# Local attention on one core: V projected in front of queries and keys, the output transposed behind them, masks ahead of the output projection

## The chip, the cores and the metric

The kernel runs on one NeuronCore of a Trainium2 chip. The metric is the device time of one execution, in microseconds; less is better. The engines are TensorE (matmuls and transpositions), VectorE, ScalarE, GpSimd and SyncE, which issues most DMAs. Each engine works through its own queue in order and waits for the others by semaphores that the code names.

## The reference

Two parts follow each other. The first, an attention over the whole sequence, is not touched here. The second is a feed-forward part of two layers, each of which is windowed attention with 8 heads of 64 and then a gated hidden layer. Its attention, cut to what matters:

```python
h = shift_token(x)
q, k, v = split(h @ wqkv)                 # 3 x 512 columns
q = l2norm(q) * qs;  k = l2norm(k) * ksc
q, k = rotary_xpos(q, k)
# windows of 64 tokens; each looks at itself and at the window before it
sim = einsum('bhwid,bhwjd->bhwij', bq * 8, bk)
sim = where(mask, -max, sim)              # causal, and no farther back than 64
out = einsum('bhwij,bhwjd->bhwid', softmax(sim), bv)
x = x + out @ wo
```

There are 4 x 1024 tokens of width 128.

## The kernel before

The tokens are worked on in tiles of 128: 8 for each of 4 batches, 32 per layer. One call of `step(b, t, end)` on each engine does a piece of several tiles at once, as a software pipeline written out by hand: it projects queries and keys of tile t+4, projects V of t+3, transposes queries and keys and forms the scores of t+2, transposes the probabilities of t+1 and multiplies them with V, and transposes, projects and stores the output of t. The order of the lines in `step` is the order on the engine's queue.

The names that the prediction uses:

- PSUM has eight banks. 0 and 1 (`BQ`) hold projected queries and keys, 2 (`BV`) projected V and later the output projection, 3 and 4 (`BT`) the transposed queries and keys and later the product with V, 5 and 6 (`BS`) the scores, 7 (`BP`) transposed probabilities, one half of the heads at a time, and before the change also the transposed output.
- VectorE: `rc` and `rs` are the two parts of the rotation, `qkn` the normalized queries and keys, `X` the sum of output projection and input, `nmx` the negated maxima of the scores (two instructions, four heads each), `ss` the sums of squares, `oinv` and `on` the division that makes the attention's output. `late` issues them as `nmx`, `ss`, `oinv`, `on`.
- ScalarE: copies out of PSUM into `qT`, `kT`, `oT`, `pT` (twice, for the two halves of the heads) and `VB`; the squares `sq`; the exponentials into `prb`; every fourth step a rounded copy `hT_main` of four tiles of input.
- TensorE: `project` (three matmuls of 512 columns: L1337, L1338, L1339), the transpositions of the output (L1397), of queries and keys (L1413) and of the probabilities (L1346), the output projection (L1433), the masks added into the scores' banks by a matmul with the identity (L1364), the scores (L1370) and the product with V (L1467). Masks and scores work on four 64x64 parts of the array, the product with V on two of 128x64, everything else on the whole array.
- GpSimd: `qkr`, the sum of `rc` and `rs`, and `rn`, the inverse norms from `ss`.

Banks are handed on by semaphores: the transpositions of queries and keys wait for `qkn_r` and for `on_r`, since banks 3 and 4 hold the product with V until `on` has read it; those of the output wait for `on_r` as well.

```python
pe.wait_ge(qkn_r, cnt(b, j, 1, 1))
if due(cnt(b, j - 1)):
    pe.wait_ge(on_r, cnt(b, j - 1))
```

With j = t+2 this asks for the `on` of tile t, the same that the output's transpositions ask for.

Of the kernel before, what the change touches and what calls it, by code (L numbers as in the profile page):

```python
# [13 lines left out]
P = 128  # L14
B, T, D = 4, 1024, 128
NT = T // P
# [926 lines left out]
def ffn(nc, block, sem, counted, sb, ps, XS, hT, ident, identb, centre, mean1, mhalf, masksb, wqkv_main, wqkv_rest, wo,  # L943
# [140 lines left out]
    def due(v):  # L1084

        return not isinstance(v, int) or v > FIRST
# [23 lines left out]
    def layer(l):  # L1110
# [68 lines left out]
        @block.scalar  # L1179
        def _(act):  # L1180
            def shifted_main(b, t):

                g = tile(b, t) // TC
                act.wait_ge(hs_r[g % 2], FIRST + 32 * (g // 2 + 1))
                if due(cnt(b, t - TC)):
                    act.wait_ge(qk_mm, cnt(b, t - TC))
                    act.wait_ge(v_mm, cnt(b, t - TC))
                nc.scalar.activation(hT_main[:, g % 2, :], hT[:, g % 2, :], ACT.Copy).then_inc(hm_r, 1)

            def keep_pT(b, j, f):  # L1190
# [12 lines left out]

            def step(b, t, end):
                if l == 0 and t == -3:
                    act.wait_ge(ini, 4)
                if l == 0 and t == -1:
                    act.wait_ge(ini, 5)
                j = t + 5
                if j % TC == 0 and j < end:  # L1210
                    shifted_main(b, j)
                if t >= 0:
                    act.wait_ge(ot_mm, cnt(b, t, 1, 1))
                    nc.scalar.activation(oT[:], ps[:, BP, :].rearrange("p (m n) -> p m n", n=P), ACT.Copy).then_inc(ot_r, 1)  # L1214
                j = t + 2
                if 0 <= j < end:
                    qp = ps[:, BT, :].rearrange("p (h n) -> p h n", n=P)
                    kp = ps[:, BT + 1, :].rearrange("p (h s n) -> p h s n", s=2, n=W)
                    act.wait_ge(tq_mm, cnt(b, j, 1, 1))
                    nc.scalar.activation(qT[:], qp, ACT.Copy).then_inc(qT_r, 1)  # L1220
                    act.wait_ge(tk_mm, cnt(b, j, 1, 1))
                    nc.scalar.activation(kT[:, :, j % 2:4:2, :], kp, ACT.Copy).then_inc(kT_r, 1)
                j = t + 1
                if 0 <= j < end:
                    keep_pT(b, j, 0)
                j = t + 4
                if 0 <= j < end:
                    act.wait_ge(rc_r, cnt(b, j, 1, 1))
                    act.wait_ge(rs_r, cnt(b, j, 2, 2))
                    if due(cnt(b, j)):  # L1230
                        act.wait_ge(ssr, cnt(b, j))
                    nc.scalar.activation(sq[:], ps[:, BQ:BQ + 2, :], ACT.Square).then_inc(sq_r, 1)  # L1232
                j = t + 1
                if 0 <= j < end:
                    keep_pT(b, j, 1)
                j = t + 3
                if 0 <= j < end:
                    act.wait_ge(v_mm, cnt(b, j, 1, 1))
                    if due(cnt(b, j - 2, 2)):
                        act.wait_ge(pv_mm, cnt(b, j - 2, 2))  # L1240
                    v = ps[:, BV, :].rearrange("p (h d) -> p h d", h=H)
                    nc.scalar.activation(VB[:, j % 4, :, 0:DH], v, ACT.Copy).then_inc(v_r, 1)
                j = t + 2
                if 0 <= j < end:
                    exps(b, j)

            loops(act, "act", step)
# [83 lines left out]
        def _(pe):  # L1331
            def project(j, bank, m):
# [5 lines left out]
                nc.tensor.matmul(ps[:, bank, :], main, wqkv_rest[:, l, w], start=False, stop=False)  # L1338
                return nc.tensor.matmul(ps[:, bank, :], main, wqkv_main[:, l, w], start=False, stop=True)  # L1339

            def transpose_probs(b, j, f):
                pe.wait_ge(e_r, cnt(b, j, 2, f + 1))
                if due(cnt(b, j, 2, f)):
                    pe.wait_ge(pt_r, cnt(b, j, 2, f))
                for h in range(4):
                    last = nc.tensor.transpose(ps[:, BP, h * P:(h + 1) * P], prb[:, j % 2, 4 * f + h, :], ident[:])  # L1346
                last.then_inc(pt_mm, 1)

            def scores_ready(b, j):

                pe.wait_ge(qT_r, cnt(b, j, 1, 1))
                pe.wait_ge(kT_r, cnt(b, j, 1, 1))
                if due(cnt(b, j, 2)):
                    pe.wait_ge(e_r, cnt(b, j, 2))

            def scores(b, j):

                own, was = j % 2, 1 - j % 2
                keys = (slice(own, 3 + was, 2 + was - own), slice(own, 4, 2))
                half = (slice(0, W), slice(W, P))  # L1360
                for w in range(2):
                    for f in range(2):
                        mask = masksb[half[f], 0 if j % NT == 0 else 1, w, :]
                        nc.tensor.matmul(ps[half[w], BS + f, :].rearrange("p (h n) -> p h n", n=P),  # L1364
                                         identb[half[f], half[f]], mask.unsqueeze(1).to_broadcast([W, 4, P]),
                                         start=True, stop=False, skip_group_check=True)
                for h in range(4):
                    for w in range(2):
                        for f in range(2):
# [5 lines left out]
            def step(b, t, end):  # L1375
                j = t + 4
                if 0 <= j < end:
# [12 lines left out]
                    for m in range(2):  # L1390
                        last = project(j, BQ + m, m)
                    last.then_inc(qk_mm, 1)
                if t >= 0:
                    pe.wait_ge(on_r, cnt(b, t, 1, 1))
                    pe.wait_ge(pt_r, cnt(b, t, 2, 2))
                    for m in range(INNER // P):
                        last = nc.tensor.transpose(ps[:, BP, m * P:(m + 1) * P], on[:, 2 * m:2 * m + 2, :].rearrange("p h d -> p (h d)"), ident[:])  # L1397
                    last.then_inc(ot_mm, 1)
                j = t + 2
                if 0 <= j < end:  # L1400
                    pe.wait_ge(qkn_r, cnt(b, j, 1, 1))
# [12 lines left out]
                                                       qkn[:, j % 2, qk, hp * P:(hp + 1) * P], ident[:])  # L1414
                        last.then_inc(done, 1)
                if t >= 0:
                    pe.wait_ge(ot_r, cnt(b, t, 1, 1))
                elif due(cnt(b, t)):
                    pe.wait_ge(ot_r, cnt(b, t))
                j = t + 1  # L1420
                if 0 <= j < end:
                    if t == -1:
                        pe.wait_ge(x_r, FIRST + (l + 1) * B * NC)
                    transpose_probs(b, j, 0)
                if t >= 0:
                    if due(cnt(b, min(t + 3, end))):
                        pe.wait_ge(v_r, cnt(b, min(t + 3, end)))
                    if due(cnt(b, t)):
                        pe.wait_ge(x1_r, cnt(b, t))
                    for m in range(INNER // P):  # L1430
                        if m == INNER // P - 1 and t + 2 < end:
                            scores_ready(b, t + 2)
# [3 lines left out]
                j = t + 2  # L1436
                if 0 <= j < end:
                    if t < 0:
                        scores_ready(b, j)
                    scores(b, j)  # L1440
                j = t + 1
                if 0 <= j < end:
                    transpose_probs(b, j, 1)
                j = t + 3
                if 0 <= j < end:
                    if due(cnt(b, max(t + 1, 0))):
                        pe.wait_ge(x1_r, cnt(b, max(t + 1, 0)))
                    if due(cnt(b, j)):
                        pe.wait_ge(v_r, cnt(b, j))
                    if l == 0 and t == -3:  # L1450
                        pe.wait_ge(exp_r, FIRST + B * NT)
                        pe.wait_ge(gs_r, FIRST + 4 * B)
                    project(j, BV, 2).then_inc(v_mm, 1)
                j = t + 1
                if 0 <= j < end:
                    pe.wait_ge(v_r, cnt(b, j, 1, 1))
# [6 lines left out]
                    for f in range(2):  # L1463
                        pe.wait_ge(pt_r, cnt(b, j, 2, f + 1))
                        for h in range(4):
                            for w, val in ((0, VA), (1, VB)):
                                last = nc.tensor.matmul(ps[w * W:(w + 1) * W, BT + f, h * (DH + 1):(h + 1) * (DH + 1)],  # L1467
                                                        pT[:, 4 * f + h, w * W:(w + 1) * W], val[:, j % 4, 2 * h + f, :],
                                                        start=True, stop=True)
                        last.then_inc(pv_mm, 1)  # L1470

            loops(pe, "pe", step)

# [308 lines left out]
```

## Time and profile before

| what | value |
|---|---|
| median of 3 runs | 953.98 us (952.45 to 954.03) |
| the profiled execution's own time | 957.23 us |
| its span, first to last instruction | 955.4 us |
| mean granted TensorE clock | 0.971 |
| TensorE matmuls, busy | 867.7 us (91%) |
| VectorE, busy | 707.0 us (74%) |
| ScalarE, busy | 609.7 us (64%) |
| GpSimd, busy | 552.2 us (58%) |

The busy times are means over stages with different limits. The ends of matmuls are modelled by the profiler, and each overlaps the next, so that the distance from start to start tells what a matmul costs and a busy TensorE is not yet a TensorE at its limit.

### The profile page before, as it was taken

The page shows a single profiled execution, that of the slowest core. Times are in us where ns is not written, and L with a number is a line of the kernel's source. Part 1 is how long each engine was busy: PE and PEld are TensorE (multiplying, and loading weights), DVE is VectorE, ACT ScalarE, POOL GpSimd, SP SyncE. Part 2 cuts the span into 40 slices and gives each one's busy share as a digit, 9 for nine tenths or more (in the row PEclk, how much of TensorE's full clock was granted, in tenths as well). Part 3 has the DMA queues.
Part 4 walks back from the last instruction along what each step waited for, and adds up shares of the span by engine and source line. Part 5 has one row for each costly group of instructions (what it writes and reads, how often), then busy time and mean ns, then how long its engine had stood idle before and what let it go on. Part 6 is the DMA issues. An engine that isn't in the chain of part 4 may idle for free.

```text
span 955.4 us, 21625 instructions
## 1 busy us (share of the span) xinstructions
PE 867.7 (91%) x8575; PEld 702.2 (73%) x8575; DVE 707.0 (74%) x1082; ACT 609.7 (64%) x1342; POOL 552.2 (58%) x303
## 2 busy tenths in 40 slices
PE   5899999998999999999879987999999999789872
PEld 4787877776888888888666765888888888656551
DVE  5657566658999999999625559899999999335775
ACT  2243443444788888887757746888887888656550
POOL 3615455517777767776406567767776776126663
PEclk9799999999999999999989999999999999989996
DMA  7200100101212221211100001221222111100001
GB/s 244 59 1 23 34 24 1 23 1 34 46 36 46 46 47 35 47 36 36 35 1 17 7 1 45 47 46 35 46 46 47 36 36 36 24 1 1 22 23 44
DMA packets 28852, 33.77 MB, mean 35 GB/s; under 512 B 6312, under 2 KB 17490, under 8 KB 28498
## 3 DMA queue, kind: packets, MB, share of 16 engines
q1 hardware_dynamic: 26866, 29.91, 13.0%
q10 hardware_dynamic: 1888, 2.49, 0.8%
q8 instruction: 70, 1.15, 0.5%
q14 instruction: 28, 0.23, 0.1%
HBM read 9.05 MB, written 2.10 MB: 12 GB/s over the span
## 4 chain that ended last, share of the span: by engine, by line
PE 76%; DVE 11%; issue 4%; ACT 4%; POOL 3%; DMA 0%; POOLq 0%; ACTq 0%; DVEq 0%
PE ps L1346 7%; PE ps L1467 6%; PE ps L1433 6%; PE ps L1413 6%; PE ps L1370 5%; PE ps L1337 5%; PE ps L1339 4%; PE ps L1338 4%; PE ps L1397 3%; PE ps L1693 3%; PE ps L1689 3%; PE ps L1690 2%; PE ps L1364 2%; PE ps L824 2%; PE ps L1723 2%
## 5 line engine op out<-in xcount | busy, mean ns | idle before, releaser
L1173 POOL TENSOR_TENSOR qkr<-rc,rs 128x1024 f32<-128x1024 f32 x64 | 152.2, 2379 | 114.7 <-DVE qkn L1291 113.0
L1175 POOL TENSOR_TENSOR rn<-ss,mhalf 128x16 f32<-128x16 f32 x64 | 186.3, 2911 | 28.2 <-DVE ss L1313 27.2
L1200 ACT ACTIVATE prb<-ps,nmx 128x128 f32<-128x128 f32 x512 | 138.7, 390 | 1.0 <-DVE nmx L1262 0.9
L1192 ACT ACTIVATE pT<-ps 128x512 f32<-128x512 f32 x128 | 77.8, 608 | 68.9 <-PE ps L1346 68.9
L1277 DVE TENSOR_TENSOR rc<-ps,tcos 128x1024 f32<-128x1024 f32 x64 | 78.3, 1224 | 27.1 <-PE ps L1339 26.9
L1337 PE MATMUL ps<-wqkv_main,hT_rest 128*128 128x512 f32 x192 | 88.3, 460 | 4.1 <-ACT sq L1232 4.1
L1262 DVE TENSOR_REDUCE nmx<-ps 128x4 f32<-128x512 f32 x128 | 82.2, 684 | 11.7 <-PE ps L1370 11.7
L1291 DVE TENSOR_TENSOR qkn<-qkr,rn 128x1024 f32<-128x1024 f32 x64 | 85.7, 1338 | 5.9 <-POOL rn L1175 5.8
L1346 PE MATMUL ps<-ident,prb 128*128 128x128 f32 x512 | 84.6, 289 | 2.4 <-ACT oT L1214 1.4
L1467 PEld LDWEIGHTS ps<-VA,pT 128*64 128x64 f32 x1024 | 65.0, 138 | 23.2 <-issue 22.6
L1283 DVE TENSOR_TENSOR rs<-ps,tsin 128x512 f32<-128x512 f32 x128 | 81.8, 681 | 0.0
L1310 DVE TENSOR_REDUCE ss<-sq 128x16 f32<-128x1024 f32 x64 | 77.3, 1208 | 1.2 <-ACT sq L1232 1.1
L1339 PE MATMUL ps<-wqkv_main,hT_main 128*128 128x512 f32 x192 | 76.9, 401 | 0.0
L1232 ACT ACTIVATE sq<-ps 128x1024 f32<-128x1024 f32 x64 | 65.8, 1028 | 17.4 <-DVE rs L1283 15.2
L1338 PE MATMUL ps<-wqkv_rest,hT_main 128*128 128x512 f32 x192 | 76.6, 399 | 0.0
L1541 POOL TENSOR_TENSOR hrs<-hvar,mhalf 128x4 f32<-128x4 f32 x16 | 16.2, 1009 | 103.3 <-DVE hvar L1639 103.3
L1467 PE MATMUL ps<-VA,pT 128*64 128x65 f32 x1024 | 74.3, 225 | 0.2
L1467 PE MATMUL ps<-VB,pT 128*64 128x65 f32 x1024 | 74.3, 225 | 0.0
L1433 PE MATMUL ps<-oT,wo 128*128 128x128 f32 x512 | 69.9, 281 | 2.2 <-ACT oT L1214 2.2
L458 ACT ACTIVATE prob<-ps,nmax 128x128 f32<-128x128 f32 (+7 forms) x32 | 23.7, 741 | 73.3 <-DVE nmax L569 73.3
L1413 PE MATMUL ps<-ident,qkn 128*128 128x128 f32 x512 | 68.7, 279 | 0.0
L1346 PEld LDWEIGHTS ps<-ident,prb 128*128 128x128 f32 x512 | 55.5, 143 | 17.3 <-issue 11.9
(199 smaller groups left out, 2249.4 us busy)
## 6 DMA issues: line engine op xcount, KB each, us to landing
VA<-VB SPq DMA_DIRECT2D x128, 130.0 KB, 2.3
hT<-XS SPq DMA_DIRECT2D x32, 128.0 KB, 2.3
out<-VB SPq DMA_DIRECT2D x8, 256.0 KB, 2.3
XS<-in_L_ffn_wqkv SPq DMA_DIRECT2D x2, 768.0 KB, 4.3
xin<-in_L_attn_x SPq DMA_DIRECT2D x3, 512.0 KB, 3.9
rel_q<-in_c_rel ACTq DMA_DIRECT2D x1, 1024.0 KB, 7.7
XS<-in_c_rot SPq DMA_DIRECT2D x1, 1024.0 KB
w<-in_L_ffn_w SPq DMA_DIRECT2D x1, 682.0 KB
```

The costliest lines, as they stand in the source:

```text
L1173: nc.gpsimd.tensor_tensor(qkr[:], rc[:], rs[:], ALU.add).then_inc(add_r, 1)
L1175: nc.gpsimd.tensor_tensor(rn16[:, j % 2, :], ss16[:, j % 2, :], mhalf[:], ALU.pow).then_inc(rn_r, 1)
L1200: last = nc.scalar.activation(prb[:, j % 2, k, :], ps[:, BS + f, h * P:(h + 1) * P], ACT.Exp, bias=nmx[:, k:k + 1])
L1262: nc.vector.tensor_reduce(nmx[:, 4 * f:4 * f + 4], ps[:, BS + f, :].rearrange("p (h n) -> p h n", n=P), AX.X, ALU.max, negate=True).then_i ...
L1291: nc.vector.tensor_tensor(qkn[:, j % 2].rearrange("p a (h d) -> p (a h) d", h=H), qkr[:].rearrange("p a (h d) -> p (a h) d", h=H), rn16[:, ...
L1337: nc.tensor.matmul(ps[:, bank, :], rest, wqkv_main[:, l, w], start=True, stop=False)
L1338: nc.tensor.matmul(ps[:, bank, :], main, wqkv_rest[:, l, w], start=False, stop=False)
L1339: return nc.tensor.matmul(ps[:, bank, :], main, wqkv_main[:, l, w], start=False, stop=True)
L1346: last = nc.tensor.transpose(ps[:, BP, h * P:(h + 1) * P], prb[:, j % 2, 4 * f + h, :], ident[:])
L1413: last = nc.tensor.transpose(ps[:, BT + qk, hp * P:(hp + 1) * P], qkn[:, j % 2, qk, hp * P:(hp + 1) * P], ident[:])
L1433: last = nc.tensor.matmul(ps[:, BV, 0:P], wo[:, l, m, :], oT[:, m, :], start=(m == 0), stop=(m == INNER // P - 1))
L1467: last = nc.tensor.matmul(ps[w * W:(w + 1) * W, BT + f, h * (DH + 1):(h + 1) * (DH + 1)], pT[:, 4 * f + h, w * W:(w + 1) * W], val[:, j % ...
```

## The change

On TensorE the pieces of `step` are put in another order, and on ScalarE the copies follow it.

- The transpositions of queries and keys come directly behind their projection, and the output's transpositions behind those. The latter write bank 2 instead of bank 7, and so wait until V has been copied out of it.
- The masks become a function of their own and are issued ahead of the output projection; the scores are issued behind the second half of the transposed probabilities instead of ahead of it.
- V of tile t+3 is projected behind the product with V, at the end of the step, so that on the queue it stands directly in front of the next step's queries and keys.
- ScalarE copies V at the head of the next step (tile t+2 there), then queries, output, keys, and both halves of the probabilities one after the other; the squares follow behind them. VectorE's, GpSimd's and SyncE's code stays as it is.

The diff, cut:

```diff
@@ ScalarE, step @@
+                j = t + 2
+                if 0 <= j < end:
+                    act.wait_ge(v_mm, cnt(b, j, 1, 1))
...
+                    nc.scalar.activation(VB[:, j % 4, :, 0:DH], v, ACT.Copy).then_inc(v_r, 1)
...
                 if t >= 0:
                     act.wait_ge(ot_mm, cnt(b, t, 1, 1))
-                    nc.scalar.activation(oT[:], ps[:, BP, :].rearrange("p (m n) -> p m n", n=P), ACT.Copy).then_inc(ot_r, 1)
+                    nc.scalar.activation(oT[:], ps[:, BV, :].rearrange("p (m n) -> p m n", n=P), ACT.Copy).then_inc(ot_r, 1)
...
                     keep_pT(b, j, 0)
+                    keep_pT(b, j, 1)
...
@@ TensorE, step @@
-                if t >= 0:
-                    pe.wait_ge(on_r, cnt(b, t, 1, 1))
-                    pe.wait_ge(pt_r, cnt(b, t, 2, 2))
-                    for m in range(INNER // P):
-                        last = nc.tensor.transpose(ps[:, BP, m * P:(m + 1) * P], on[:, 2 * m:2 * m + 2, :].rearrange("p h d -> p (h d)"), ident[:])
-                    last.then_inc(ot_mm, 1)
...
                 if t >= 0:
-                    pe.wait_ge(ot_r, cnt(b, t, 1, 1))
-                elif due(cnt(b, t)):
-                    pe.wait_ge(ot_r, cnt(b, t))
+                    pe.wait_ge(on_r, cnt(b, t, 1, 1))
+                    pe.wait_ge(v_r, cnt(b, min(t + 3, end)))
+                    for m in range(INNER // P):
+                        last = nc.tensor.transpose(ps[:, BV, m * P:(m + 1) * P], on[:, 2 * m:2 * m + 2, :].rearrange("p h d -> p (h d)"), ident[:])
+                    last.then_inc(ot_mm, 1)
...
                     transpose_probs(b, j, 0)
+                j = t + 2
+                if 0 <= j < end:
+                    masks(b, j)
                 if t >= 0:
...
+                    pe.wait_ge(ot_r, cnt(b, t, 1, 1))
                     for m in range(INNER // P):
...
                     last.then_inc(wo_mm, 1)
+                j = t + 1
+                if 0 <= j < end:
+                    transpose_probs(b, j, 1)
                 j = t + 2
                 if 0 <= j < end:
...
                     scores(b, j)
-                j = t + 1
-                if 0 <= j < end:
-                    transpose_probs(b, j, 1)
```

The block that projects V of t+3 moves unchanged from here to the end of TensorE's `step`.

TensorE's queue in a full step before, from the last matmul of the projected keys to the first product with V:

```order
L1339 MATMUL ps<-wqkv_main,hT_main 128x512
L1397 MATMUL ps<-ident,on 128x128 x4
L1413 MATMUL ps<-ident,qkn 128x128 x8
L1346 MATMUL ps<-ident,prb 128x128 x4
L1433 MATMUL ps<-oT,wo 128x128 x4
L1364 MATMUL ps<-masksb,identb 64x512 x4
L1370 MATMUL ps<-kT,qT 64x128 x16
L1346 MATMUL ps<-ident,prb 128x128 x4
L1337 MATMUL ps<-wqkv_main,hT_rest 128x512
L1338 MATMUL ps<-wqkv_rest,hT_main 128x512
L1339 MATMUL ps<-wqkv_main,hT_main 128x512
L1467 MATMUL ps<-VA,pT 64x65
```

The same place on TensorE's queue in the changed kernel (the lines' numbers are its own):

```order
L1339 MATMUL ps<-wqkv_main,hT_main 128x512
L1408 MATMUL ps<-ident,qkn 128x128 x8
L1415 MATMUL ps<-ident,on 128x128 x4
L1348 MATMUL ps<-ident,prb 128x128 x4
L1358 MATMUL ps<-masksb,identb 64x512 x4
L1428 MATMUL ps<-oT,wo 128x128 x4
L1348 MATMUL ps<-ident,prb 128x128 x4
L1371 MATMUL ps<-kT,qT 64x128 x16
L1450 MATMUL ps<-VA,pT 64x65
```

Between the step's first transposition and the scores there now stand four transpositions of probabilities more, and masks and scores no longer follow each other. The three matmuls of V are gone from here.

ScalarE's queue in a full step before, from one copy of the output to the next:

```order
L1214 ACTIVATE oT<-ps 128x512
L1220 ACTIVATE qT<-ps 128x512
L1222 ACTIVATE kT<-ps 128x8x64
L1192 ACTIVATE pT<-ps 128x512
L1232 ACTIVATE sq<-ps 128x1024
L1192 ACTIVATE pT<-ps 128x512
L1242 ACTIVATE VB<-ps 128x8x64
L1200 ACTIVATE prb<-ps,nmx 128x128 x8
```

ScalarE's queue in a full step of the changed kernel, from the copy of V to the exponentials:

```order
L1218 ACTIVATE VB<-ps 128x8x64
L1223 ACTIVATE qT<-ps 128x512
L1226 ACTIVATE oT<-ps 128x512
L1231 ACTIVATE kT<-ps 128x8x64
L1192 ACTIVATE pT<-ps 128x512 x2
L1242 ACTIVATE sq<-ps 128x1024
L1200 ACTIVATE prb<-ps,nmx 128x128 x8
```

V's copy moved from ahead of the exponentials to the head of the step, the output's copy behind that of the queries, and the squares behind the second half of the probabilities.

## Rows read from the trace of the kernel before

**Rows 1.** Span and mean granted TensorE clock of the core.
```profile
core 0: 955.4 us, clock 0.971
```

**Rows 2.** Busy us (instructions) of each engine in three stretches: both attentions, what follows.
```profile
core 0: us, PE busy (x) PEld busy (x) DVE busy (x) ACT busy (x) POOL busy (x), PEclk, DMA share, GB/s
252.82:457.71 204.89, 204.89 (x2732) 172.75 (x2731) 188.09 (x287) 167.83 (x396) 145.10 (x59) 1.00 0.19 42
609.78:806.91 197.13, 197.13 (x2627) 166.09 (x2626) 181.11 (x275) 161.39 (x381) 139.81 (x57) 1.00 0.19 43
458.00:566.00 108.00, 96.60 (x680) 72.25 (x678) 50.00 (x82) 72.96 (x136) 45.78 (x36) 0.97 0.05 11
```

**Rows 3.** TensorE's timeline of one step: start us, us, engine, line, operation, tiles.
```profile
315.69 0.60 PE L1397 MATMUL ps<-ident,on 128*128 128x128 f32 x4
316.13 1.04 PE L1413 MATMUL ps<-ident,qkn 128*128 128x128 f32 x8
317.00 0.63 PE L1346 MATMUL ps<-ident,prb 128*128 128x128 f32 x4
317.47 1.06 PE L1433 MATMUL ps<-oT,wo 128*128 128x128 f32 x8
318.46 0.41 PE L1364 MATMUL ps<-masksb,identb 64*64 64x512 bf16 x4
318.70 1.04 PE L1370 MATMUL ps<-kT,qT 64*64 64x128 f32 x32
319.68 0.66 PE L1346 MATMUL ps<-ident,prb 128*128 128x128 f32 x4
...
320.96 0.27 PE L1467 MATMUL ps<-VA,pT 128*64 128x65 f32 x1
...
321.89 0.22 PE L1467 MATMUL ps<-VB,pT 128*64 128x65 f32 x1
322.04 0.50 PE L1337 MATMUL ps<-wqkv_main,hT_rest 128*128 128x512 f32 x1
...
323.54 0.60 PE L1397 MATMUL ps<-ident,on 128*128 128x128 f32 x4
```

**Rows 4.** VectorE's timeline of the same step; in brackets idle time and its end.
```profile
315.89 1.23 DVE L1277 TENSOR_TENSOR rc<-ps,tcos 128x1024 f32<-128x1024 f32 x1 [0.46 <-PE ps L1339]
...
319.82 1.29 DVE L1262 TENSOR_REDUCE nmx<-ps 128x4 f32<-128x512 f32 x2 [0.17 <-PE ps L1370]
321.03 1.21 DVE L1310 TENSOR_REDUCE ss<-sq 128x16 f32<-128x1024 f32 x1
...
322.59 0.69 DVE L1321 TENSOR_TENSOR on<-ps,oinv 128x512 f32<-128x512 f32 x1
```

**Rows 5.** ScalarE's timeline of the same step.
```profile
316.33 0.60 ACT L1214 ACTIVATE oT<-ps 128x512 f32<-128x512 f32 x1 [0.45 <-PE ps L1397]
316.83 0.59 ACT L1220 ACTIVATE qT<-ps 128x512 f32<-128x512 f32 x1
317.30 0.61 ACT L1222 ACTIVATE kT<-ps 128x512 f32<-128x512 f32 x1
317.78 0.62 ACT L1192 ACTIVATE pT<-ps 128x512 f32<-128x512 f32 x1
318.40 1.02 ACT L1232 ACTIVATE sq<-ps 128x1024 f32<-128x1024 f32 x1
...
321.56 2.17 ACT L1200 ACTIVATE prb<-ps,nmx 128x128 f32<-128x128 f32 x8
```

**Rows 6.** Timeline of one of the longer steps, weight loads (PEld) included.
```profile
299.87 0.60 PE L1397 MATMUL ps<-ident,on 128*128 128x128 f32 x4
...
304.23 1.27 DVE L1262 TENSOR_REDUCE nmx<-ps 128x4 f32<-128x512 f32 x2
...
306.99 0.69 DVE L1321 TENSOR_TENSOR on<-ps,oinv 128x512 f32<-128x512 f32 x1
...
307.73 0.47 PEld L1397 LDWEIGHTS ps<-ident,on 128*128 128x128 f32 x4 [0.16 <-DVE on L1321]
307.85 0.60 PE L1397 MATMUL ps<-ident,on 128*128 128x128 f32 x4
```

More of the change, by code:

```diff
@@ L1211, in step @@
                     shifted_main(b, j)
-                if t >= 0:
-                    act.wait_ge(ot_mm, cnt(b, t, 1, 1))
-                    nc.scalar.activation(oT[:], ps[:, BP, :].rearrange("p (m n) -> p m n", n=P), ACT.Copy).then_inc(ot_r, 1)
+                j = t + 2
+                if 0 <= j < end:
+                    act.wait_ge(v_mm, cnt(b, j, 1, 1))
+                    if due(cnt(b, j - 2, 2)):
+                        act.wait_ge(pv_mm, cnt(b, j - 2, 2))
+                    v = ps[:, BV, :].rearrange("p (h d) -> p h d", h=H)
+                    nc.scalar.activation(VB[:, j % 4, :, 0:DH], v, ACT.Copy).then_inc(v_r, 1)
                 j = t + 2
@@ L1217, in step @@
                     qp = ps[:, BT, :].rearrange("p (h n) -> p h n", n=P)
-                    kp = ps[:, BT + 1, :].rearrange("p (h s n) -> p h s n", s=2, n=W)
                     act.wait_ge(tq_mm, cnt(b, j, 1, 1))
                     nc.scalar.activation(qT[:], qp, ACT.Copy).then_inc(qT_r, 1)
+                if t >= 0:
+                    act.wait_ge(ot_mm, cnt(b, t, 1, 1))
+                    nc.scalar.activation(oT[:], ps[:, BV, :].rearrange("p (m n) -> p m n", n=P), ACT.Copy).then_inc(ot_r, 1)
+                j = t + 2
+                if 0 <= j < end:
+                    kp = ps[:, BT + 1, :].rearrange("p (h s n) -> p h s n", s=2, n=W)
                     act.wait_ge(tk_mm, cnt(b, j, 1, 1))
@@ L1232, in step @@
                     nc.scalar.activation(sq[:], ps[:, BQ:BQ + 2, :], ACT.Square).then_inc(sq_r, 1)
-                j = t + 1
-                if 0 <= j < end:
[L1235 to L1242, printed above, removed]
                 j = t + 2
@@ L1339, in project @@
                 return nc.tensor.matmul(ps[:, bank, :], main, wqkv_main[:, l, w], start=False, stop=True)
+            half = (slice(0, W), slice(W, P))
             def transpose_probs(b, j, f):
@@ L1347, in transpose_probs, with masks @@
                 last.then_inc(pt_mm, 1)
-            def scores_ready(b, j):
-                pe.wait_ge(qT_r, cnt(b, j, 1, 1))
-                pe.wait_ge(kT_r, cnt(b, j, 1, 1))
+            def masks(b, j):
                 if due(cnt(b, j, 2)):
                     pe.wait_ge(e_r, cnt(b, j, 2))
[L1356 to L1360, printed above, removed]
                 for w in range(2):
@@ L1366, in scores @@
                                          start=True, stop=False, skip_group_check=True)
+            def scores(b, j):
+                own, was = j % 2, 1 - j % 2
+                keys = (slice(own, 3 + was, 2 + was - own), slice(own, 4, 2))
+                pe.wait_ge(qT_r, cnt(b, j, 1, 1))
+                pe.wait_ge(kT_r, cnt(b, j, 1, 1))
                 for h in range(4):
@@ L1392, in step @@
                     last.then_inc(qk_mm, 1)
-                if t >= 0:
-                    pe.wait_ge(on_r, cnt(b, t, 1, 1))
-                    pe.wait_ge(pt_r, cnt(b, t, 2, 2))
-                    for m in range(INNER // P):
-                        last = nc.tensor.transpose(ps[:, BP, m * P:(m + 1) * P], on[:, 2 * m:2 * m + 2, :].rearrange("p h d -> p (h d)"), ident[:])
-                    last.then_inc(ot_mm, 1)
                 j = t + 2
@@ L1424, in step @@
                     transpose_probs(b, j, 0)
+                j = t + 2
+                if 0 <= j < end:
+                    masks(b, j)
                 if t >= 0:
[L1426 to L1429, printed above, removed]
+                    pe.wait_ge(ot_r, cnt(b, t, 1, 1))
                     for m in range(INNER // P):
-                        if m == INNER // P - 1 and t + 2 < end:
-                            scores_ready(b, t + 2)
                         last = nc.tensor.matmul(ps[:, BV, 0:P], wo[:, l, m, :], oT[:, m, :],
@@ L1435, in step @@
                     last.then_inc(wo_mm, 1)
[L1436 to L1440, printed above, removed]
                 j = t + 1
@@ L1443, in step @@
                     transpose_probs(b, j, 1)
-                j = t + 3
+                j = t + 2
                 if 0 <= j < end:
[L1446 to L1453, printed above, removed]
+                    scores(b, j)
                 j = t + 1
@@ L1470, in step @@
                         last.then_inc(pv_mm, 1)
+                j = t + 3
+                if 0 <= j < end:
+                    if due(cnt(b, max(t + 1, 0))):
+                        pe.wait_ge(x1_r, cnt(b, max(t + 1, 0)))
+                    if due(cnt(b, j)):
+                        pe.wait_ge(v_r, cnt(b, j))
+                    if l == 0 and t == -3:
+                        pe.wait_ge(exp_r, FIRST + B * NT)
+                        pe.wait_ge(gs_r, FIRST + 4 * B)
+                    project(j, BV, 2).then_inc(v_mm, 1)
             loops(pe, "pe", step)
```

## The prediction

> **What bounds the kernel now.** I read the span and the windows first. The two attention stretches of [rows 2] hold 26 and 25 whole steps: VectorE issues 11 instructions in a step, and 287 and 275 of them are counted there. So a step takes 204.89 / 26 = 7.88 us, and the 56 full steps of both layers, 441 us, are nearly half of the 955.4 us of [rows 1]. In these stretches TensorE is busy all the time at a granted clock of 1.00 (the 2.4 GHz level), VectorE for 188.09 of 204.89 us. Outside the attention of the second part the diff touches nothing.
>
> Busy matmuls may still hide waits, so I then read one step in order of time. [rows 3] show TensorE from one transposition of the output to the next: 323.54 - 315.69 = 7.85 us, with no hole that a wait would leave. The small delays stand where the array changes how it is split. The masks (64x64 tiles) begin 0.99 us after the output projection, whose 8 passes take 0.11 each (a transposition in four takes 0.44, 316.13 - 315.69): 0.10 is lost.
>
> VectorE's rows [rows 4] show the second bound. It reduces the maxima as soon as the scores end (318.70 + 1.04 = 319.74; `nmx` starts at 319.82, 0.08 later). Behind them on its queue stand `ss` and then `on`, which ends at 322.59 + 0.69 = 323.28, 3.46 after `nmx` began. TensorE's next step opens with work that waits for `on`. So scores, maxima, sums of squares, `on`, transpositions and scores again form a ring. Its slack can be read: a released TensorE needs 0.17 us (in [rows 6] `on` ends at 307.68, and the first matmul comes at 307.85), and here 323.54 - 323.28 = 0.26 passes. That leaves 0.09. The longer steps say the same. There `nmx` starts 4.36 us after the step's first transposition and not 4.13, 0.23 later, and the step takes 7.98 us, 0.13 more. So the slack is **0.10 us**: how much later the scores may come before the step grows, one for one.
>
> **The change, part by part.** No instruction is added or removed, nor is one made larger. What counts is where the scores come to stand in the ring.
>
> *Transpositions swapped.* Queries and keys (8) now come before the output (4). `tq` waits for `on` too, as the reader sees in its code, so the ring still closes at the first transposition. All twelve together take 317.00 - 315.69 = 1.31 in either order [rows 3].
>
> *Probabilities, first half.* 317.47 - 317.00 = 0.47, ending at 1.78.
>
> *Masks ahead of the output projection.* 0.10 for the new split, so they begin at 1.88. Before, scores of the same split followed 0.24 later [rows 3]; now the whole-array output projection follows. No row shows masks followed by it. Below, it costs 0.24, as into the scores. Above, it waits until the masks end as whole-array work does behind the scores: that begins at 319.68, 0.06 before the scores' end, so 0.41 - 0.06 = 0.35. I take 0.35, since the change of split is what the two have in common: start at 2.23. Its 8 passes take 0.89, to 3.12. (It also waits for the whole output copy, which by the sums below is through at 1.51 + 0.60; released 0.17 later it starts at 2.28, and nothing changes.)
>
> The Trainium skill, TensorEngine Tiling (Array Packing), Tiling Modes, says that a change of tiling mode drains the engine. The trace agrees: at three such changes in [rows 3] the new work starts just before the modelled end of the old (318.46 against 318.53, 319.68 against 319.74, 322.04 against 322.11), each time 0.06 to 0.07, while an unchanged mode overlaps by 0.16 (316.13 against 316.29). By that page the masks alone in front of whole-array work pay a drain of their own, which speaks against this edit and against the faster rival below.
>
> *Probabilities, second half, moved ahead of the scores.* They share bank 7 with the first half and must wait until ScalarE has copied it. Before, output projection, masks and scores (319.68 - 317.47 = 2.21) covered that copy. Now only masks and output projection do. ScalarE goes through query copy, output copy, key copy, first-half copy [rows 5]. The output's transpositions now start at 317.00 - 316.13 = 0.87 and end 0.60 later, at 1.47. ScalarE starts 0.04 behind such an end (316.29 to 316.33), at 1.51. Output copy 0.50, key copy 0.48, first-half copy 0.62: 3.11. TensorE released 0.17 later: **3.28**, 0.16 behind the 3.12 above. The four transpositions take 0.44 and the change of split 0.10: the scores begin at 3.82. Before they began at 318.70 - 315.69 = 3.01. They are **0.81 late**, of which 0.10 is slack. The step becomes 7.85 + 0.71 = 8.56. Cross-check round the ring: 3.82 + 1.04 + 0.08 + 3.46 + 0.17 = 8.57.
>
> *V behind its product.* The three matmuls of V leave the ring and fill TensorE while VectorE is still at `on`. By its own sum TensorE would need, in the new order, 1.31 + 0.47 + 0.10 + 0.35 + 0.89 + 0.44 + 0.10 for the part above, 0.98 for the scores up to the next split, 1.08 for the value products, 1.50 for queries and keys with the split ahead of them, and for V half of the rest of that, 0.70 [rows 3]: 7.92 us. It then waits some 0.64 us for `on` in each step. The move gains nothing while the ring is longer, and costs nothing either.
>
> *Copies and helpers.* V's copy now opens ScalarE's step. The maxima start at 3.82 + 1.04 + 0.08 = 4.94; the exponentials follow half of them (0.69 later, half of 1.29 and a latency) and take 2.17 [rows 5], to about 7.9. V's copy, a bank like the output's 0.60, ends before the next step at 8.56, and the output's transpositions, which need its bank, come 0.87 later still. The squares now stand behind the second-half copy: 3.28 + 0.60 + 0.04, then 0.60, then 1.02 give 5.54, and VectorE wants them when the maxima are through, at 4.94 + 1.21 = 6.15 [rows 4]. GpSimd's two instructions shift with `ss`; the normalization that uses them stands on VectorE's queue just ahead of its new wait for the scores, so lateness there is absorbed. V's transfer into the second buffer is issued later in the step than before, but its reader stands more than a step away. None of these is on the path.
>
> *Sum.* 8.56 - 7.88 = 0.68 per step. Each layer has 28 steps with a full ring. The first of each comes out of an empty pipeline, so I count 54: 54 x 0.68 = 37 us. The profiled execution of 957.23 us becomes 994; against the median of the runs shown (953.98, 0.3% less) that is **991 us**.
>
> *Bounds.* All are told, like the rivals, on the base of the median. The least that the moved transpositions can cost is their 0.44 alone, with free splits and an early copy: 0.44 - 0.10 + 7.85 - 7.88 = 0.31 per step, 17 us, 971. Without the wait for the copy, the scores start at 3.12 + 0.54 = 3.66: 0.52 per step, 28 us, 982. At the top, a further 0.06 at another split and 0.7 in four steps near the layers' ends, which run between the hidden layer's matmuls, give 0.74 x 54 + 3 = 43 us, 997.
>
> **The rivals.**
>
> *TensorE stays the bound.* Were the ring slacker than I read it, the step would be the 7.92 us above: +0.04 x 54 = 2 us, 956. For it speaks that TensorE has no hole now; against it, that the longer steps already give 0.13 for 0.23 of lateness. It decides if the scores come no more than 0.10 late. Chance 0.08.
>
> *Faster.* Nine projections in one piece, and no change of split at the masks: without the 0.10 ahead of them and with 0.24 behind them, TensorE needs 7.92 - 0.21 = 7.71, which is 0.17 less per step, 9 us: 945. It has the same point of decision, 0.10 us of lateness, and the drains seen in [rows 3] stand against it. Chance 0.06.
>
> *Slower by the clock.* TensorE idle for 7% of a step might lower its granted clock. In the stretch behind the first attention TensorE is busy for 96.60 of 108.00 us and the clock is 0.97 [rows 2]. At 0.97 the 4.9 us of TensorE's work in the ring grow by 0.15: +8 us, 999. Against it: a step's hole is some 0.6 us, and that stretch lost no more than 0.03 with 11.4 us of holes. Chance 0.07.
>
> **How the numbers follow.** The ring, at its bounds of 971 to 997, has 0.79. The range 969 to 999 takes in both bounds and reaches just to the case of the clock; what it leaves out is about 2 in 10. A measurement here tells about 0.2% from no change, 1.9 us. The faster rival and a small part of the second give faster 0.07; most of TensorE as the bound lies within or at the edge of 0.2%: same 0.05; slower 0.88.
>
> **What would show it.** Steps of about 8.56 us between two `rc`. TensorE idle by about half a microsecond ahead of the query transpositions, released by `on`. VectorE without its 0.46 us ahead of `rc` and with about 1 us of waiting for the scores ahead of `nmx`. The second-half transpositions 3.28 us after the step's first, released by the first-half copy; if they come at 3.1, 982 is nearer. I am wrong if `on` is ready when TensorE's projections end: then steps near 7.9 say that the ring had more slack, and steps far over 8.6 that something on ScalarE, which I count as covered, is not.

## The result, and the profile after

The changed kernel takes **994.22 us** (median of 4 runs, 993.97 to 994.40) against 953.98. Measured beside it, the kernel before took 954.00 (median of 4, 952.45 to 962.48); the ratio of the two is 1.040 [1.0363, 1.0436]. Forecast were 991, between 969 and 999. In the last of the comparisons below, one execution of either kernel took 2.1 ms; both are left out.

The span and the windows of the changed kernel, as [rows 1, 2] for the one before:

```profile
core 0: 992.5 us, clock 0.971
```

```profile
core 0: us, PE busy (x) PEld busy (x) DVE busy (x) ACT busy (x) POOL busy (x), PEclk, DMA share, GB/s
250.77:474.16 223.39, 215.79 (x2730) 174.69 (x2730) 191.88 (x287) 168.37 (x397) 144.79 (x59) 1.00 0.17 39
620.09:843.49 223.40, 215.86 (x2730) 174.71 (x2730) 191.87 (x287) 168.35 (x397) 144.84 (x59) 1.00 0.17 39
```

Both stretches hold 26 steps (287 instructions of VectorE, 11 a step), so a step takes 223.39 / 26 = 8.59 us where it took 7.88 in the mean (+0.71) and 7.85 in the step of [rows 3] (+0.74). For the first time TensorE has holes, 7.6 us in a stretch. The chain of work that ended last, by engine, before and then after, says the same in shares:

```profile
PE 76%; DVE 11%; issue 4%; ACT 4%; POOL 3%; DMA 0%; POOLq 0%; ACTq 0%; DVEq 0%
```

```profile
PE 57%; DVE 30%; issue 5%; ACT 3%; POOL 3%; DMA 0%; POOLq 0%; ACTq 0%; DVEq 0%
```

The 52 steps between these bounds cost 52 x 0.712 = 37.0 us, which is nearly the whole growth of the span (992.5 - 955.4 = 37.1). The rest cancels there: the layers' first steps, the gap between the layers and the tail are 2.5 us longer, and the first part, which the change doesn't touch, was 2.4 us shorter in this execution (first rotation at 206.28 instead of 208.69). Against the median, which isn't tied to that one long first part, the 2.5 show: 37 + 2.5 is 39.5 of the 40.2 us.

One step on TensorE, as [rows 3] (start us, us, engine, line, operation, tiles; in brackets idle time and what ended it):

```profile
328.33 1.06 PE L1408 MATMUL ps<-ident,qkn 128*128 128x128 f32 x8 [0.31 <-DVE on L1321]
329.23 0.60 PE L1415 MATMUL ps<-ident,on 128*128 128x128 f32 x4
329.67 0.60 PE L1348 MATMUL ps<-ident,prb 128*128 128x128 f32 x4
330.20 0.41 PE L1358 MATMUL ps<-masksb,identb 64*64 64x512 bf16 x4
330.54 1.16 PE L1428 MATMUL ps<-oT,wo 128*128 128x128 f32 x8
331.59 0.63 PE L1348 MATMUL ps<-ident,prb 128*128 128x128 f32 x4
332.15 1.10 PE L1371 MATMUL ps<-kT,qT 64*64 64x128 f32 x32
...
336.93 1.06 PE L1408 MATMUL ps<-ident,qkn 128*128 128x128 f32 x8 [0.29 <-DVE on L1321]
```

The same step on VectorE, as [rows 4]:

```profile
328.10 1.22 DVE L1277 TENSOR_TENSOR rc<-ps,tcos 128x1024 f32<-128x1024 f32 x1
...
333.32 1.29 DVE L1262 TENSOR_REDUCE nmx<-ps 128x4 f32<-128x512 f32 x2 [1.29 <-PE ps L1371]
334.52 1.21 DVE L1310 TENSOR_REDUCE ss<-sq 128x16 f32<-128x1024 f32 x1
...
336.09 0.69 DVE L1321 TENSOR_TENSOR on<-ps,oinv 128x512 f32<-128x512 f32 x1
336.69 1.22 DVE L1277 TENSOR_TENSOR rc<-ps,tcos 128x1024 f32<-128x1024 f32 x1
```

And on ScalarE, as [rows 5]:

```profile
329.00 0.60 ACT L1223 ACTIVATE qT<-ps 128x512 f32<-128x512 f32 x1 [0.88 <-PE ps L1408]
329.87 0.60 ACT L1226 ACTIVATE oT<-ps 128x512 f32<-128x512 f32 x1 [0.28 <-PE ps L1415]
330.36 0.59 ACT L1231 ACTIVATE kT<-ps 128x512 f32<-128x512 f32 x1
330.84 0.60 ACT L1192 ACTIVATE pT<-ps 128x512 f32<-128x512 f32 x1
332.25 0.60 ACT L1192 ACTIVATE pT<-ps 128x512 f32<-128x512 f32 x1 [0.81 <-PE ps L1348]
332.75 1.02 ACT L1242 ACTIVATE sq<-ps 128x1024 f32<-128x1024 f32 x1
334.04 2.19 ACT L1200 ACTIVATE prb<-ps,nmx 128x128 f32<-128x128 f32 x8 [0.28 <-DVE nmx L1262]
```

TensorE begins its step when `on` comes. The scores start 332.15 - 328.33 = 3.82 after it (3.01 before), VectorE waits 1.29 us for them, and 0.46 us of idle time ahead of `rc` are gone. From `nmx` to the end of `on`, 336.09 + 0.69 = 336.78, are 3.46, as before. TensorE follows 0.15 later: the ring is closed.

### The profile page after: what moved, and what is told of

Same layout as the page of the kernel before. It is cut to its first block, busy times and chain, and to the rows that moved or that the text cites. A ratio compares the mean times of both kernels' runs of the same rounds, so it can differ in the third digit from the quotient of the medians.

```text
span 992.5 us, 21559 instructions
## 1 busy us (share of the span) xinstructions
PE 892.2 (90%) x8575; PEld 705.4 (71%) x8575; DVE 714.3 (72%) x1082; ACT 611.5 (62%) x1342; POOL 551.9 (56%) x303
## 4 chain that ended last, share of the span: by engine, by line
PE 57%; DVE 30%; issue 5%; ACT 3%; POOL 3%; DMA 0%; POOLq 0%; ACTq 0%; DVEq 0%
DVE nmx L1262 8%; DVE ss L1310 7%; PE ps L1428 7%; PE ps L1371 7%; PE ps L1408 6%; PE ps L1348 6%; DVE on L1321 4%; PE ps L1415 3%; PE ps L1686 3%; PE ps L1682 2%; PE ps L1683 2%; PE ps L1358 2%; PE ps L824 2%; PE ps L1716 2%; POOL rn L1175 1%
## 5 line engine op out<-in xcount | busy, mean ns | idle before, releaser
L1291 DVE TENSOR_TENSOR qkn<-qkr,rn 128x1024 f32<-128x1024 f32 x64 | 92.5, 1445 | 6.1 <-POOL rn L1175 6.0
L1408 PEld LDWEIGHTS ps<-ident,qkn 128*128 128x128 f32 x512 | 56.8, 144 | 46.0 <-issue 45.5
L1337 PE MATMUL ps<-wqkv_main,hT_rest 128*128 128x512 f32 x192 | 83.5, 435 | 4.2 <-ACT sq L1242 4.2
L1348 PE MATMUL ps<-ident,prb 128*128 128x128 f32 x512 | 80.5, 281 | 2.6 <-ACT pT L1192 2.6
L1428 PE MATMUL ps<-oT,wo 128*128 128x128 f32 x512 | 76.0, 293 | 2.2 <-ACT oT L1226 2.2
L1428 PEld LDWEIGHTS ps<-oT,wo 128*128 128x128 f32 x512 | 63.6, 195 | 16.8 <-ACT oT L1226 16.8
```

Of the source, the lines that this page charges most:

```text
L1291: nc.vector.tensor_tensor(qkn[:, j % 2].rearrange("p a (h d) -> p (a h) d", h=H), qkr[:].rearrange("p a (h d) -> p (a h) d", h=H), rn16[:, ...
L1337: nc.tensor.matmul(ps[:, bank, :], rest, wqkv_main[:, l, w], start=True, stop=False)
L1408: last = nc.tensor.transpose(ps[:, BT + qk, hp * P:(hp + 1) * P], qkn[:, j % 2, qk, hp * P:(hp + 1) * P], ident[:])
```

## The experiments

The theory is the ring: the scores come later, and everything on VectorE behind them, with `on` as the last, then holds TensorE's next step. The rivals are TensorE's own work in the new order (changes of the array's split, holes, clock), V's place, and the masks. Each ratio is to the kernel before as it was measured beside that run: medians of 956.53 us for the first four, 956.99 for the next three, 956.75 for the last.

**The moved transpositions alone.** In the kernel before, only the second-half transpositions go ahead of the scores.

```diff
                     last.then_inc(wo_mm, 1)
+                j = t + 1
+                if 0 <= j < end:
+                    transpose_probs(b, j, 1)
...
                     scores(b, j)
-                j = t + 1
-                if 0 <= j < end:
-                    transpose_probs(b, j, 1)
```

> The kernel before with one part of the change alone: the second half of the transposed probabilities stands ahead of masks and scores; all else as before. Ring (scores, maxima, sums of squares, the division on, transpositions, scores): the transpositions wait for the first half's copy, which ends 2.71 us after the step's first transposition, and come at 2.88; the scores begin at 3.66 instead of 3.01, and of the 0.65 us the slack takes 0.10. Step 8.40 us, 54 x 0.52 = +28 us, about 982. TensorE's own work and its changes of split (rival): as many changes of split as before, nothing added, 954 to 956. V's place and bank (rival): untouched here, 954.

Measured: 988.43 us (986.37 to 993.08), ratio 1.0349 [1.0307, 1.0391], with steps of 8.335 us. TensorE and VectorE of this kernel in one step:

```profile
320.04 0.66 PE L1397 MATMUL ps<-ident,on 128*128 128x128 f32 x4
...
321.88 1.06 PE L1433 MATMUL ps<-oT,wo 128*128 128x128 f32 x8
322.94 0.63 PE L1346 MATMUL ps<-ident,prb 128*128 128x128 f32 x4
...
323.74 1.04 PE L1370 MATMUL ps<-kT,qT 64*64 64x128 f32 x32
...
327.95 0.39 PE L1339 MATMUL ps<-wqkv_main,hT_main 128*128 128x512 f32 x1
328.37 0.42 PEld L1397 LDWEIGHTS ps<-ident,on 128*128 128x128 f32 x4 [0.46 <-DVE on L1321]
```

```profile
324.86 1.29 DVE L1262 TENSOR_REDUCE nmx<-ps 128x4 f32<-128x512 f32 x2 [1.05 <-PE ps L1370]
...
327.63 0.69 DVE L1321 TENSOR_TENSOR on<-ps,oinv 128x512 f32<-128x512 f32 x1
```

The scores start 3.70 after the step's first transposition, 0.69 late, and the step grows from 7.85 to 8.335, by 0.485. This one edit makes the ring bind: TensorE's next step begins 0.42 after the start of the last projection (328.37 - 327.95), where 0.23 to 0.24 is the undisturbed distance (323.31 to 323.54 in the kernel before), and its weight load (PEld) waited for `on`. These 0.18 us hardly show as a hole, since the modelled end of the projection covers them. Another 0.17 of the growth stands behind the output projection, where the second half waits for the first-half copy (1.06 instead of the 0.89 of its 8 passes). The ring absorbs 0.69 - 0.485 = 0.20, more than the 0.10 of the prediction: `on` ended at 328.32 here and TensorE followed at 328.37, 0.05 later and not 0.17 as the prediction read in [rows 6].

The time lies above what the steps add (against their mean of 7.88 before, 52 x 0.455 = 24 us, 980 with the 956.53 beside it). Some 8 us more lie at the layers' edges by the medians, and more in the profiled execution, which at 993.08 was the longest of the four. Its first steps of the second layer, and then those of the kernel before, as windows (columns as above):

```profile
594.00:622.00 28.00, 23.78 (x255) 18.55 (x254) 21.46 (x31) 18.58 (x44) 19.77 (x9) 0.83 0.19 43
```

```profile
578.00:602.00 24.00, 20.07 (x255) 16.24 (x254) 21.47 (x31) 18.66 (x43) 18.50 (x9) 0.97 0.20 45
```

The same 255 matmuls take 28 us instead of 24, at a granted clock of 0.83 instead of 0.97. Why the clock was lower there wasn't found out; one execution of each doesn't tell whether the edit has a part in it.

**Scores first again.** In the changed kernel the scores go ahead of the second half, and V ahead of its product; the squares stand between the two copies of the probabilities.

```diff
                     last.then_inc(wo_mm, 1)
+                j = t + 2
+                if 0 <= j < end:
+                    scores(b, j)
                 j = t + 1
                 if 0 <= j < end:
                     transpose_probs(b, j, 1)
...
+                    project(j, BV, 2).then_inc(v_mm, 1)
```

> The changed kernel with the second half of the probabilities back behind the scores, and with what belongs to that place: V projected ahead of its product, the squares between the two copies. Swapped transpositions, the bank of V for the output and the masks ahead of the output projection stay. Ring: the scores begin at about 3.3 us, 0.29 later than before, of which 0.10 is slack: steps of 8.04 us, about 963. Changes of split (rival): one more of them than in the changed kernel, so 994 or more. V's place (rival): V is back too, so this run alone does not part it from the ring; the run with V alone put back does.

Measured: 973.55 us (969.80 to 975.42), ratio 1.0173 [1.0129, 1.0217], steps of 8.18. The window of the first layer's 26 steps:

```profile
252.96:465.60 212.64, 212.64 (x2732) 174.06 (x2731) 188.51 (x287) 165.49 (x396) 145.09 (x59) 1.00 0.18 41
```

TensorE is busy without a hole, and VectorE has its idle 0.47 us ahead of `rc` again: the ring is gone, and half of the loss with it. The number was a miss: I had followed the ring only, and not added up TensorE, whose array changes its split six times in this order (masks, output projection, scores, second half, product with V, projections) and four times before.

**V put back.** In the changed kernel, only the projection of V goes back ahead of its product.

```diff
                     scores(b, j)
+                j = t + 3
+                if 0 <= j < end:
...
+                    project(j, BV, 2).then_inc(v_mm, 1)
...
-                    project(j, BV, 2).then_inc(v_mm, 1)
```

> The changed kernel with only V put back in front of its product. Ring: V is not in it, and the product with V, 0.7 us later, still ends over half a microsecond before VectorE asks for it: no change, 994 within 2. V's place or bank (rival): if that were what costs, most of the 40 us come back, 954 to 975.

Measured: 996.60 us (993.99 to 999.41), ratio 1.0428 [1.0390, 1.0467], steps of 8.59 as in the changed kernel. V's place neither costs nor gives anything while the ring is the longer one.

**`on` ahead of `ss`.** In the changed kernel, VectorE divides before it sums the squares.

```diff
@@ VectorE, late @@
                     largest(b, j)
-                j = t + 4
...
-                    nc.vector.tensor_scalar(r, r, 1e-24, None, ALU.max).then_inc(ssr, 1)
...
                                             r.unsqueeze(3).to_broadcast([P, 2, 4, DH]), ALU.mult).then_inc(on_r, 1)
+                j = t + 4
...
+                    nc.vector.tensor_scalar(r, r, 1e-24, None, ALU.max).then_inc(ssr, 1)
```

> The changed kernel with VectorE's division (oinv, on) ahead of the sums of squares, nothing else. Ring: 1.32 us of it are cut out, and another limit takes over: the inverse norms on GpSimd now end about 0.7 us after VectorE asks for them, which gives steps of about 8.1 us, some 968; TensorE's own 7.92 is the floor, 958. If TensorE's splits or ScalarE's order of copies made the step (rivals), nothing moves: 994.

Measured: 969.70 us (966.26 to 971.90), ratio 1.0143 [1.0104, 1.0182]. TensorE's order is that of the changed kernel to the last instruction; shortening VectorE's part of the ring alone gives 25 us back. One step, from one transposition of the queries to the next, as a window, and the row on VectorE that now waits longest:

```profile
315.23:323.34 8.11, 8.11 (x106) 6.79 (x105) 7.27 (x12) 6.57 (x16) 5.30 (x2) 1.00 0.16 36
```

```profile
318.88 1.22 DVE L1291 TENSOR_TENSOR qkn<-qkr,rn 128x1024 f32<-128x1024 f32 x1 [0.77 <-POOL rn L1175]
```

TensorE has no hole left, and its next step follows the last projection at the undisturbed distance of 0.24 us: 8.11 us is what it needs in the new order without the wait for `on`. One step in four is longer (8.89 us between two `rc`, mean 8.18). VectorE waits 0.77 for GpSimd's norms, which follow the later `ss`; that comes out of its idle time.

**Masks back.** In the changed kernel, the masks stand directly ahead of the scores again.

```diff
-                j = t + 2
-                if 0 <= j < end:
-                    masks(b, j)
                 if t >= 0:
...
                     last.then_inc(wo_mm, 1)
...
+                    masks(b, j)
...
                     scores(b, j)
```

> The changed kernel with only the masks put back, directly ahead of the scores. Ring: the output projection then has nothing in front of it while ScalarE copies the output; that copy ends 2.11 us after the step's first transposition, so the projection starts at 2.26 and not 0.34 earlier than in the changed kernel, and the masks now stand between the second half of the probabilities and the scores: scores at 4.04 instead of 3.82, steps of 8.81 us, 994 + 54 x 0.22 = 1006. Changes of split (rival): the array changes its split once less in a step; if that were the cost, steps come down by 0.1 to 0.2 us, 983 to 989.

Measured: 1008.59 us (1004.15 to 1010.14), ratio 1.0516 [1.0466, 1.0566], steps of 8.78. TensorE and VectorE of this kernel:

```profile
326.18 1.16 PE L1425 MATMUL ps<-oT,wo 128*128 128x128 f32 x8 [0.25 <-ACT oT L1226]
327.25 0.63 PE L1348 MATMUL ps<-ident,prb 128*128 128x128 f32 x4
327.81 0.41 PE L1358 MATMUL ps<-masksb,identb 64*64 64x512 bf16 x4
```

```profile
329.17 1.29 DVE L1262 TENSOR_REDUCE nmx<-ps 128x4 f32<-128x512 f32 x2 [1.50 <-PE ps L1371]
```

The output projection now waits for its copy, and the masks' 0.24 come behind it. Where the change put them, ahead of the output projection, they fill that wait: 0.19 per step in its favour.

**The first-half copy early.** In the changed kernel, ScalarE copies the first half of the probabilities ahead of the keys.

```diff
+                j = t + 1
+                if 0 <= j < end:
+                    keep_pT(b, j, 0)
                 j = t + 2
...
-                    keep_pT(b, j, 0)
                     keep_pT(b, j, 1)
```

> The changed kernel with ScalarE copying the first half of the probabilities ahead of the keys. Ring: the second half then no longer waits for that copy, only for the output projection's end, which in the changed kernel's trace comes at 3.20 of its 3.26 us: 0.06 per step, 991. By the prediction's own sum (3.28 against 3.12) it would be 0.16, 985. ScalarE's order as the main cause (rival): most of the 40 us come back.

Measured: steps of 8.509, 0.083 less; the whole time, 994.71 us (988.57 to 996.31), ratio 1.0374 [1.0329, 1.0420], can't be told from the changed kernel's. So the wait for that copy was real and 0.08 long, where the prediction had 0.16.

**Another order.** TensorE: first half of the probabilities; the output, transposed into a bank of scores that is free by then; queries and keys; second half; output projection; masks; scores; product with V; V; queries and keys of the next tile. ScalarE's copies follow. Work that doesn't wait for `on` opens the step, and the split changes three times.

```diff
@@ TensorE, step @@
+                    transpose_probs(b, j, 0)
+                if t >= 0:
+                    pe.wait_ge(on_r, cnt(b, t, 1, 1))
+                    pe.wait_ge(e_r, cnt(b, min(t + 2, end), 2))
...
+                        last = nc.tensor.transpose(ps[:, BS, m * P:(m + 1) * P], on[:, 2 * m:2 * m + 2, :].rearrange("p h d -> p (h d)"), ident[:])
...
+                    transpose_probs(b, j, 1)
                 if t >= 0:
                     pe.wait_ge(ot_r, cnt(b, t, 1, 1))
+                    pe.wait_ge(v_r, cnt(b, min(t + 3, end)))
...
+                    masks(b, j)
...
                     scores(b, j)
```

> An order made for the ring. TensorE: first half of the probabilities (it does not need on), then the output's transpositions, into a bank of the scores that the exponentials have left, queries and keys, second half, output projection, masks, scores, product with V, V, queries and keys of the next step. ScalarE copies in that order. Masks, scores and the product with V follow each other, so the array leaves and takes up the whole-array mode once and not twice in a step. Ring: on is wanted 0.44 us after the step's first transposition and the scores come at about 3.4, which gives 7.73; TensorE's own sum is 7.7. Steps of 7.75 us, 54 x 0.13 = 7 us less than the kernel before: 947, between 940 and 954. If the chain of copies on ScalarE cannot keep up (V, probabilities, output, queries, keys): 8.0 or more, 960.

Measured: **944.03 us** (942.39 to 945.58), ratio to the kernel before 0.9857 [0.9825, 0.9889]: better than both. Steps take 7.67 us, every fourth 8.06, 7.76 in the mean. No run parts the two things that this order changes; but TensorE was dense before too, with slack left in the ring, so having one change of split less is the likelier source of the gain. TensorE and ScalarE, the latter in such a fourth step:

```profile
318.17 0.60 PE L1350 MATMUL ps<-ident,prb 128*128 128x128 f32 x4
318.61 0.60 PE L1405 MATMUL ps<-ident,on 128*128 128x128 f32 x4
...
321.34 0.41 PE L1360 MATMUL ps<-masksb,identb 64*64 64x512 bf16 x4
321.58 1.04 PE L1373 MATMUL ps<-kT,qT 64*64 64x128 f32 x32
...
325.85 0.60 PE L1350 MATMUL ps<-ident,prb 128*128 128x128 f32 x4
```

```profile
325.44 0.68 ACT L1188 ACTIVATE hT_main<-hT 128x512 fp32r<-128x512 f32 x1
325.96 0.65 ACT L1218 ACTIVATE VB<-ps 128x512 f32<-128x512 f32 x1
326.49 0.60 ACT L1192 ACTIVATE pT<-ps 128x512 f32<-128x512 f32 x1
```

**That order, with `hT_main` later.**

```diff
@@ ScalarE, step, of the order above @@
-                j = t + 5
-                if j % TC == 0 and j < end:
-                    shifted_main(b, j)
...
                     nc.scalar.activation(kT[:, :, j % 2:4:2, :], kp, ACT.Copy).then_inc(kT_r, 1)
+                j = t + 5
+                if j % TC == 0 and j < end:
+                    shifted_main(b, j)
```

> The order of the run named best, with one copy moved: ScalarE's copy hT_main, which every fourth step has, stands behind the keys' copy and ahead of the second-half copy of the probabilities, instead of ahead of the copy of V. In best, three steps of four took 7.67 us, with TensorE dense, and the fourth 8.06, where hT_main's 0.68 us stood ahead of V and of the first-half copy. If that place is what makes the fourth step long, all steps take 7.67: 13 x 0.39 = 5 us less than best, 939 us (935 to 944). Rival: GpSimd's hT_rest and with it the rotation, which follow hT_main, come late in those steps and become the wait: they stay at about 8.0 and the time at 943 to 945.

Measured: 946.91 us (942.56 to 947.51), ratio 0.9890 [0.9864, 0.9916]. The fourth step fell to 7.85, so the mean to 7.714: 2.5 us less in 52 steps, half of what was expected. The time didn't fall: in the two profiled executions the gap between the layers and the tail are 1.8 and 3.5 us longer (109.30 and 149.36 us against 107.47 and 145.83). The window at the end of the first layer's attention, of the order above and then of this kernel:

```profile
450.00:475.00 25.00, 20.03 (x298) 16.62 (x296) 13.94 (x24) 17.41 (x45) 7.92 (x3) 1.00 0.15 33
```

```profile
450.00:475.00 25.00, 21.46 (x297) 18.15 (x295) 12.79 (x22) 16.07 (x39) 7.67 (x3) 0.93 0.15 33
```

The granted clock is 0.93 there instead of 1.00, with as much work. That shows where the gain went in this execution; what lowers the clock stays open, and so does whether the edit has to do with it.

## Why the prediction was right, and where its sums were off

- **The mechanism**, scores, `nmx`, `ss`, `on` and TensorE in a ring, holds: moving the scores back removes it, shortening VectorE's part of it gives 25 us, V's place does nothing. The step was forecast at 8.56 to 8.57 and is 8.59.
- **Where the scores stand.** Masks 1.88 forecast, 1.87 measured; output projection 2.23 and 2.21, with the bound of 0.35 for masks followed by whole-array work and not that of 0.24; second half 3.28 and 3.26; scores 3.82 and 3.82. The scores themselves took 1.10 instead of 1.04, so `nmx` starts at 4.99 and not at 4.94.
- **The wait for the first-half copy** was over-sized: 0.16 in the sum, 0.08 by the experiment. The output projection ends not at 3.12 but some 0.1 later, as its 8 passes take 1.16 and not 1.06. That belongs to the change of split behind the masks, which the sum thus under-sized; two errors cancelled. In the changed kernel the output's copy ends only 0.07 ahead of the projection, so it might be that wait; with the masks put back, a wait for the copy and no change of split gives the same 1.16. But in one step of the kernel with `on` ahead of `ss` the copy is through at 485.17, 0.25 ahead, and the projection still starts 0.34 behind the masks and takes 1.16:

```profile
484.57 0.60 ACT L1226 ACTIVATE oT<-ps 128x512 f32<-128x512 f32 x1 [1.11 <-PE ps L1415]
485.08 0.41 PE L1358 MATMUL ps<-masksb,identb 64*64 64x512 bf16 x4
485.42 1.16 PE L1428 MATMUL ps<-oT,wo 128*128 128x128 f32 x8
```

- **The slack of 0.10** was misread, in both of its readings. The 0.17 of [rows 6] is no release: the transposition at 307.85 stands 0.24 behind the last projection, the undisturbed distance, while its weights were already being loaded 0.05 after `on`. And the longer step isn't made longer by the ring. Of its 0.13, 0.11 stand ahead of V's projection (0.52 behind the second half, where the step of [rows 3] has 0.41), which waits for VectorE's `X`, through at 304.31:

```profile
303.85 0.66 PE L1346 MATMUL ps<-ident,prb 128*128 128x128 f32 x4
304.37 0.50 PE L1337 MATMUL ps<-wqkv_main,hT_rest 128*128 128x512 f32 x1
...
307.61 0.40 PE L1339 MATMUL ps<-wqkv_main,hT_main 128*128 128x512 f32 x1
```

```profile
304.03 0.28 DVE L1297 TENSOR_TENSOR X<-ps,XS 128x128 f32<-128x128 f32 x1
```

With a release of 0.05 the slack of the order before is 0.26 - 0.05 = 0.21, as the moved transpositions alone bear out (0.20). In the changed order the release happens to be 0.15 (336.78 to 336.93), which leaves 0.11. So 0.10 was right there by luck: `nmx` is 4.99 - 4.13 = 0.86 late, and the step grows by 0.74.
- **TensorE's own sum** was too small: 7.92 forecast, 8.11 measured with `on` out of the way. 0.10 of that is the longer output projection, 0.06 the longer scores. So TensorE waits 8.59 - 8.11 = 0.48 us a step for `on` and not the 0.64 of the sum; 0.3 of it shows as a hole. The rival "TensorE stays the bound" would have given not 956 but a loss of 0.23 x 52 = 12 us, some 966. "Faster" was as wrong: the masks alone in front of whole-array work do cost a change of split, 0.34 to the next start in the rows above where masks ahead of scores cost 0.24.
- **The edges** weren't in the sum: about 2.5 us, the larger part of the 3 us by which 991 was too low. The sum had two steps more at 0.68, which is 1.4 us, and 52 at 0.03 too little, which is 1.6.
- **The clock** rival: a granted clock of 1.00 in the new stretches and 0.971 over the span, as before. The holes of 0.3 us a step did not lower it.

## What to carry to other kernels

When work is moved on a busy engine, first follow from its result, through the other engines' queues in their order, to the next thing that the engine waits for; the slack of that ring is the price of lateness, and a dense engine hides it. Read how long a release takes only where the engine did stand waiting, that is, where its next pass comes later than the usual distance behind the one before. Then add up the engine's own work in the new order too, with each change of the array's split. Open a step with work that doesn't wait for the ring's last result, and keep work of one split together: that order won 1.4%.

## What the runs showed of the hardware

- **A change of the array's split costs more than the 0.10 us that stands between two rows.** Dense steps took 7.68 us with three changes, 7.85 with four, 8.18 with six: some 0.17 for each. With five it is 8.11, of which 0.08 is the wait for the first-half copy. This is an estimate, as the orders differ in other things too. The Trainium skill, TensorEngine Tiling (Array Packing), Tiling Modes, has a change drain the engine; these steps, with the same matmuls, agree.
- **A released TensorE follows the end of `on` by 0.05 us in the order before and by 0.15 in the changed one** (328.32 to 328.37 with the output's transpositions in front, 336.78 to 336.93 with those of queries and keys). Why the two differ isn't shown.
- **The granted clock at the layers' edges differs between executions with the same work there** (0.83 and 0.97, 0.93 and 1.00 above), and can take as much as the steps give: here 5 us against 2.5. The same kernel does it too: of the eleven executions of the kernel before that were measured beside the masks put back, one took 952.65 us at a mean clock of 0.972 and one 962.62 at 0.958.
